# Latent-attention layer with gated feed-forward: the norm of the first projection issued one step later, and the transposes of the output projection issued ahead of the layer norm

### What is the reference?

```python
q_a = hidden_states @ q_a_w.T                      # 2048 -> 1536
q = rmsnorm(q_a, q_a_ln_w) @ q_b_w.T               # -> 16 heads of 128 + 64
ckv_full = hidden_states @ kv_a_w.T                # 2048 -> 512 + 64
ckv, k_pe_raw = (ckv_full[..., :512], ckv_full[..., 512:])
kv = rmsnorm(ckv, kv_a_ln_w) @ kv_b_w.T
q_pe = q_pe * cos + rotate_half(q_pe) * sin
k_pe = k_pe * cos + rotate_half(k_pe) * sin
scores = jnp.einsum('bhqd,bhkd->bhqk', query, key_s) * SCALE
probs = softmax(where(causal, scores, -inf))
attn = jnp.einsum('bhqk,bhkd->bhqd', probs, v)
return attn.reshape(B, S, H * VD) @ o_w.T
...
x = _layernorm(x + attention(x))
g = xf @ gate_w.T * gate_s
u = xf @ up_w.T * up_s
x = _layernorm(x + (silu(g) * u) @ down_w.T * down_s)
```

### What does the change do?

In the first stage the norm and rotary work of a tile is no longer issued right behind the tile's matmuls, but one tile later, behind the transposes of the next tile and the casts of the x after it, just ahead of the transposes back. Within it, the statistics of pQA and pCKV are computed side by side, and the rotary part comes last. The three matmul loops over d become one, with a single signal at the end. In the output projection the transposes of the tile before are issued between the tile's matmuls and its add, instead of behind its apply; TensorE's own order stays as it was there.

```diff
--- before.py
+++ after.py
@@ -354,16 +354,45 @@
                 gctr = 0
                 pend_epi = None
 
-                def emit_a1_epi(pi, pt, pqa_mm, kpe_mm, ckv_mm):
+                def emit_a1_epi(pi, pt, pmm):
                     nonlocal pqa_free, pckv_free, pkpe_free
                     P.w("scalar", sAct, sAct.n)
-                    P.w("scalar", tMM, pqa_mm)
+                    P.w("scalar", tMM, pmm)
                     P.op("scalar", lambda e: e.activation(
                         junk[:, 0:QL], pQA[:], AF.Square,
                         accum_out=stats[:, 0:1]), inc=sAct)
                     sq_qa = sAct.n
+                    P.op("scalar", lambda e: e.activation(
+                        junk[:, 1536:1536 + LAT], pCKV[:], AF.Square,
+                        accum_out=stats[:, 3:4]), inc=sAct)
+                    sq_ckv = sAct.n
+                    P.w("vector", sAct, sq_qa)
+                    P.op("vector", lambda e: e.tensor_scalar(
+                        stats[:, 1:2], stats[:, 0:1], rql[:], EPS_RMS,
+                        op0=ALU.mult, op1=ALU.add), inc=vStat)
+                    P.w("vector", sAct, sq_ckv)
+                    P.op("vector", lambda e: e.tensor_scalar(
+                        stats[:, 4:5], stats[:, 3:4], 1.0 / LAT, EPS_RMS,
+                        op0=ALU.mult, op1=ALU.add), inc=vStat)
+                    P.w("vector", vStat, vStat.n)
+                    P.op("vector", lambda e: e.reciprocal(stats[:, 1:2], stats[:, 1:2]), inc=vStat)
+                    P.op("vector", lambda e: e.reciprocal(stats[:, 4:5], stats[:, 4:5]), inc=vStat)
+                    P.w("scalar", vStat, vStat.n)
+                    P.op("scalar", lambda e: e.activation(
+                        stats[:, 2:3], stats[:, 1:2], AF.Sqrt), inc=sAct)
+                    P.op("scalar", lambda e: e.activation(
+                        stats[:, 5:6], stats[:, 4:5], AF.Sqrt), inc=sAct)
+                    P.w("scalar", sAct, sAct.n)
+                    P.op("scalar", lambda e, pi=pi: e.activation(
+                        rq_tm[pi][:], pQA[:], AF.Copy,
+                        scale=stats[:, 2:3]), inc=sAct)
+                    pqa_free = (sAct, sAct.n)
+                    P.op("scalar", lambda e, pi=pi: e.activation(
+                        ckv_tm[pi][:], pCKV[:], AF.Copy,
+                        scale=stats[:, 5:6]), inc=sAct)
+                    pckv_free = (sAct, sAct.n)
                     P.w("vector", dC1, tm_ld)
-                    P.w("vector", tMM, kpe_mm)
+                    P.w("vector", tMM, pmm)
                     P.op("vector", lambda e: e.tensor_copy(kpe_sc[:], pKPE[:]), inc=vE)
                     pkpe_free = (vE, vE.n)
                     P.w("vector", vE, vE.n)
@@ -377,43 +406,7 @@
                     P.w("vector", vE, vE.n)
                     P.op("vector", lambda e: e.tensor_add(
                         kpe_bf[:], kpe_r1[:], kpe_r2[:]), inc=vE)
-                    kpe_done = vE.n
-                    P.w("vector", sAct, sq_qa)
-                    P.op("vector", lambda e: e.tensor_scalar(
-                        stats[:, 1:2], stats[:, 0:1], rql[:], EPS_RMS,
-                        op0=ALU.mult, op1=ALU.add), inc=vStat)
-                    P.w("vector", vStat, vStat.n)
-                    P.op("vector", lambda e: e.reciprocal(stats[:, 1:2], stats[:, 1:2]), inc=vStat)
-                    r_qa = vStat.n
-                    P.w("scalar", vStat, r_qa)
-                    P.op("scalar", lambda e: e.activation(
-                        stats[:, 2:3], stats[:, 1:2], AF.Sqrt), inc=sAct)
-                    P.w("scalar", sAct, sAct.n)
-                    P.op("scalar", lambda e, pi=pi: e.activation(
-                        rq_tm[pi][:], pQA[:], AF.Copy,
-                        scale=stats[:, 2:3]), inc=sAct)
-                    pqa_free = (sAct, sAct.n)
-                    P.w("scalar", tMM, ckv_mm)
-                    P.op("scalar", lambda e: e.activation(
-                        junk[:, 1536:1536 + LAT], pCKV[:], AF.Square,
-                        accum_out=stats[:, 3:4]), inc=sAct)
-                    sq_ckv = sAct.n
-                    P.w("vector", sAct, sq_ckv)
-                    P.op("vector", lambda e: e.tensor_scalar(
-                        stats[:, 4:5], stats[:, 3:4], 1.0 / LAT, EPS_RMS,
-                        op0=ALU.mult, op1=ALU.add), inc=vStat)
-                    P.w("vector", vStat, vStat.n)
-                    P.op("vector", lambda e: e.reciprocal(stats[:, 4:5], stats[:, 4:5]), inc=vStat)
-                    r_ckv = vStat.n
-                    P.w("scalar", vStat, r_ckv)
-                    P.op("scalar", lambda e: e.activation(
-                        stats[:, 5:6], stats[:, 4:5], AF.Sqrt), inc=sAct)
-                    P.w("scalar", sAct, sAct.n)
-                    P.op("scalar", lambda e, pi=pi: e.activation(
-                        ckv_tm[pi][:], pCKV[:], AF.Copy,
-                        scale=stats[:, 5:6]), inc=sAct)
-                    pckv_free = (sAct, sAct.n)
-                    return kpe_done
+                    return vE.n
 
                 def emit_a1_tr(pi, pt, pkpe_done):
                     nonlocal gctr
@@ -488,7 +481,8 @@
                         x_cast_t[t + 1] = load_cast(
                             x_hbm[(t + 1) * 128:(t + 2) * 128, :], x_tm_bf[ni], 0, D)
                     if pend_epi is not None:
-                        emit_a1_tr(*pend_epi)
+                        kd = emit_a1_epi(*pend_epi)
+                        emit_a1_tr(pend_epi[0], pend_epi[1], kd)
                     P.w("tensor", cW, a1_w)
                     P.w("tensor", vE, x_fm_done)
                     P.wf("tensor", pqa_free)
@@ -501,28 +495,21 @@
                                 pQA[:, j * 512:(j + 1) * 512],
                                 x0fm_t[i][:, d * 128:(d + 1) * 128],
                                 qa_w_bf[:, d * QL + j * 512:d * QL + (j + 1) * 512],
-                                start=st, stop=sp),
-                                inc=(tMM if (sp and j == 2) else None))
-                    pqa_mm = tMM.n
-                    for d in range(DC):
-                        st, sp = (d == 0), (d == DC - 1)
+                                start=st, stop=sp))
+                        P.op("tensor", lambda e, i=i, d=d, st=st, sp=sp: e.matmul(
+                            pCKV[:], x0fm_t[i][:, d * 128:(d + 1) * 128],
+                            kva_w_bf[:, d * KVA:d * KVA + LAT],
+                            start=st, stop=sp))
                         P.op("tensor", lambda e, i=i, d=d, st=st, sp=sp: e.matmul(
                             pKPE[:], x0fm_t[i][:, d * 128:(d + 1) * 128],
                             kva_w_bf[:, d * KVA + LAT:d * KVA + KVA],
                             start=st, stop=sp), inc=(tMM if sp else None))
-                    kpe_mm = tMM.n
-                    for d in range(DC):
-                        st, sp = (d == 0), (d == DC - 1)
-                        P.op("tensor", lambda e, i=i, d=d, st=st, sp=sp: e.matmul(
-                            pCKV[:], x0fm_t[i][:, d * 128:(d + 1) * 128],
-                            kva_w_bf[:, d * KVA:d * KVA + LAT],
-                            start=st, stop=sp), inc=(tMM if sp else None))
                     a1_mm = tMM.n
                     x0_free[i] = (tMM, a1_mm)
-                    kd = emit_a1_epi(i, t, pqa_mm, kpe_mm, a1_mm)
-                    pend_epi = (i, t, kd)
-
-                emit_a1_tr(*pend_epi)
+                    pend_epi = (i, t, a1_mm)
+
+                kd = emit_a1_epi(*pend_epi)
+                emit_a1_tr(pend_epi[0], pend_epi[1], kd)
                 a1_done_v = vE.n
                 kpe_hi_done = 0
 
@@ -981,6 +968,9 @@
                             start=st, stop=sp),
                             inc=(tMM if (sp and j == 3) else None))
                 op_mm = tMM.n
+                if pend_tr is not None:
+                    emit_x1_transposes(*pend_tr)
+                    pend_tr = None
                 P.w("vector", tMM, op_mm)
                 P.w("vector", dGs[i], x_ld)
                 P.wf("vector", x2_free)
@@ -1023,8 +1013,6 @@
                     op0=ALU.subtract, op1=ALU.mult), inc=vE)
                 x1tm_done = vE.n
                 x2_free = (vE, x1tm_done)
-                if pend_tr is not None:
-                    emit_x1_transposes(*pend_tr)
                 pend_tr = (t, i, x1tm_done)
             emit_x1_transposes(*pend_tr)
```

### What did one profiled run look like?

The page is one execution under the profiler, slowest core; times in us unless marked ns, Lnnn a source line. Parts: engine busy times, 40 slices in busy tenths (PEclk is TensorE's granted clock), DMA queues, the critical chain, the costliest instruction groups (busy, mean ns, idle before and its releaser), DMA issues.

```text
span 5401.7 us, 67269 instructions; the slowest of 8 cores (5364.7 to 5401.7 us)
## 1 busy us (share of the span) xinstructions
PE 3807.6 (70%) x20050; PEld 1834.1 (34%) x20400; DVE 1915.2 (35%) x4134; ACT 1614.0 (30%) x3184; POOL 325.8 (6%) x581
## 2 busy tenths in 40 slices
PE   0566677666666666665465599985999599859996
PEld 0233232233333333333122244442444244424443
DVE  2223224444444444443223333323332333223323
ACT  0111100055555545454100033222332233223322
POOL 0000000000000000000000011111111111111111
PEclk9877788778787778787677799998999799989998
DMA  4211120000000000002401098767987588759975
GB/s 124 56 40 40 53 68 27 22 9 5 9 5 9 7 9 5 9 1 56 109 32 39 29 283 276 253 216 213 278 272 250 189 281 282 242 185 285 286 254 180
DMA packets 207284, 673.47 MB, mean 125 GB/s; under 512 B 30240, under 2 KB 30752, under 8 KB 202848
## 3 DMA queue, kind: packets, MB, share of 16 engines
q1 hardware_dynamic: 120528, 340.64, 19.9%
q0 software_dynamic: 78928, 310.68, 18.2%
q10 hardware_dynamic: 7488, 17.83, 1.1%
HBM read 652.01 MB, written 16.78 MB: 124 GB/s over the span
## 4 chain that ended last, share of the span: by engine, by line
PE 35%; DMA 31%; DVE 12%; issue 11%; ACT 9%; another core or an unknown queue 1%; DVEq 1%; SPq 0%; ACTq 0%; POOL 0%; POOLq 0%
DMA stg_gp<-up_l 19%; PE pD L1187 6%; DMA stg_gp<-down_c 5%; PE pPT L597 5%; PE pOP L977 5%; PE pQA L500 4%; ACT Ebuf L882 3%; PE pO L831 3%; ACT PTsb L854 3%; PE pPT L847 2%; DVE ubf L244 2%; PE pS L794 2%; DMA stage<-ow_l 2%; PE pS L805 2%; DVE stats L812 1%
## 5 line engine op out<-in xcount | busy, mean ns | idle before, releaser
L1107 PE MATMUL pG<-OX,gbf 128*128 128x512 bf16 x2760 | 639.7, 382 | 130.5 <-ACT gbf L235 127.8
L1116 PE MATMUL pU<-OX,ubf 128*128 128x512 bf16 x2756 | 638.4, 382 | 124.8 <-DVE ubf L244 121.3
L1187 PE MATMUL pD<-h_fm,dbf 128*128 128x512 bf16 x2756 | 623.9, 383 | 82.4 <-DVE dbf L244 74.3
L244 DVE CAST ubf<-stg_gp 128x1024 bf16<-128x1024 f32 x352 | 244.6, 695 | 857.8 <-DMA stg_gp<-up_l 830.6
L831 PE MATMUL pO<-PTsb,vtm 128*128 128x128 bf16 x2176 | 240.3, 240 | 314.4 <-ACT PTsb L854 308.8
L1107 PEld LDWEIGHTS pG<-OX,gbf 128*128 128x128 bf16 x2816 | 277.3, 99 | 464.4 <-issue 137.7
L1116 PEld LDWEIGHTS pU<-OX,ubf 128*128 128x128 bf16 x2816 | 269.2, 98 | 482.1 <-issue 181.9
L1187 PEld LDWEIGHTS pD<-h_fm,dbf 128*128 128x128 bf16 x2816 | 272.8, 98 | 421.1 <-issue 122.0
L854 ACT CAST PTsb<-pPT 128x512 bf16<-128x512 f32 (+3 forms) x640 | 313.3, 525 | 269.5 <-PE pPT L847 268.2
L1129 ACT ACTIVATE sig<-pG,gates_sb 128x512 bf16<-128x512 f32 x176 | 121.0, 687 | 870.6 <-DVE tmid L1134 633.6
L882 ACT ACTIVATE Ebuf<-pS,stats 128x512 bf16<-128x512 f32 (+3 forms) x512 | 314.7, 622 | 207.1 <-DVE stats L873 202.8
(11 more groups left out here) (133 smaller groups left out, 3631.6 us busy)
## 6 DMA issues: line engine op xcount, KB each, us to landing
stg_gp<-up_l POOLq DMA_DIRECT2D x352, 512.0 KB, 6.1
stg_sy<-gate_l SPq DMA_DIRECT2D x352, 512.0 KB, 6.2
stg_sy<-down_c SPq DMA_DIRECT2D x128, 512.0 KB, 5.3
stg_gp<-down_c POOLq DMA_DIRECT2D x128, 512.0 KB, 5.1
stg_sy<-down_c SPq DMA_DIRECT2D x64, 384.0 KB, 6.3
stg_gp<-down_c POOLq DMA_DIRECT2D x64, 384.0 KB, 4.5
stage<-x SPq DMA_DIRECT2D x64, 256.0 KB, 3.4
xst<-x POOLq DMA_DIRECT2D x16, 1024.0 KB, 5.1
```

What stands on the lines that cost most here:

```text
L244: e.tensor_copy(d[:, a:a + cc], tiles[i][:, 0:cc]), inc=cP)
L1107: P.op("tensor", lambda e, wi=wi, d=d, gc0=gc0: e.matmul(pG[wi][:], gbf[wi][:, d * 128:(d + 1) * 128], OX[:, d * S + gc0:d * S + gc0 + 512 ...
L1116: P.op("tensor", lambda e, wi=wi, d=d, gc0=gc0: e.matmul(pU[wi][:], ubf[wi][:, d * 128:(d + 1) * 128], OX[:, d * S + gc0:d * S + gc0 + 512 ...
L1187: P.op("tensor", lambda e, di=di, hh=hh, jj=jj, ii=ii: e.matmul(pD[di][:], dbf[hh][:, jj * 128:(jj + 1) * 128], h_fm[:, ii * 512:(ii + 1) ...
```

### What were the times without the change?

| | before |
|---|---|
| time, median of 2 runs | 5474.6 us (5469.35 to 5479.85) |
| the profiled execution's own time | 5403.29 us |
| its span (slowest core, core 0) | 5401.7 us |
| TensorE busy | 70% of the span |
| VectorE, ACT busy | 35%, 30% |
| mean granted TensorE clock, cores | 0.863 to 0.867 |
| granted clock, 163 to 627 us (the first stage's tiles) | 0.80 |
| granted clock, 2700 to 3100 us (the output projection's tiles) | 0.73 |
| TensorE's wait for the evictions of the x1tm transposes, in all | 186.8 us, 49 times |
| ACT's copy of pQA, of pCKV | 1.54 us, 0.69 us |

### Did it help?

The edit saved 0.73% of the run time.

The changed kernel takes 5396.54 us (median of 32 runs) where the kernel before takes 5444.39 us (median of 31): a ratio of 0.9927, 95% interval 0.9898 to 0.9956, so 0.7% faster, about 40 us. The medians are over all runs, while every ratio here compares only runs in which no half of the chip ran at a lower granted clock than the other; of the kernel with the projection's half alone, one run of four is of that kind. In the profiled run of the changed kernel core 2 took 5426.7 us, as its stretch behind the last pOP matmul lasted 2405.8 us and not 2316.1 us as on core 0.

What follows compares the result with a forecast made beforehand. VectorE's order at tile boundaries, not TensorE, was taken to bound both loops. The projection's 84 us saved against the first stage's 44 us lost gave net -40 us, with 10 us more for the clock: 5425 us, range 5380 to 5460.

Steps and rivals of the forecast that it cites:

- The projection's pause, forecast as 14 x 6.0 = 84 us less: Output projection: evictions ahead of the add let each tile's matmuls start 6.0 us earlier, 84 us less over 14 tiles.
- The mis-sized term: Output projection: a shorter pause may keep the clock up, saving up to 2 us a tile more; counted as 10 us.
- The first stage, forecast as 15 x 2.9 = 44 us more: First stage: the norm behind the casts puts the matmul start at +15.0 instead of 12.1 us, 2.9 us more a tile.
- The merged matmul loop costs zero: First stage: merging the matmul loops keeps columns and weight loads, so it changes the time by zero.
- The way to the other side: First stage: late copies drop the clock and expose KPE's weight loads, over 6 us a tile, 90 us, giving 5480 us.

### Why was the prediction right?

- **The main cause of the measured outcome.** The kernel is faster because the output projection's evictions of the tile before (VectorE's copies of its transposes out of PSUM) stand ahead of the add on VectorE, which shortens TensorE's pause between two tiles' matmuls. On core 0 the pause fell from 14.32 to 7.67 us and the projection from 527.9 to 431.0 us, and with this half put in alone the projection took 430.7 us and the profiled run 5300.9 us beside 5393 and 5406 us of the kernel before. The first stage gives a little under half of it back, 42.9 us from its first to its last matmul (433.4 to 476.3 us), because the copies and transposes that TensorE waits for were moved behind casts that wait for a DMA. The two loops together make 54.0 us on core 0, and 54.0 us as the mean of seven cores. The ratio of 0.9927 is 40 us, and these seven cores' spans fell by 43.7 us: some 10 us were lost outside the two loops, in no stretch that an experiment isolates, and their cause stays open.
- **The projection's pause, forecast as 14 x 6.0 = 84 us less: right, a little small.** It measured 14 x 6.65 = 93 us. The mechanism was exactly VectorE's order: in both kernels TensorE has the transposes of the tile before queued ahead of the next matmuls, and in the kernel before they waited for an eviction that VectorE ran only behind the layer norm's apply. The Trainium skill, "TensorE: Matmul & The Clock Gate", section "Architectural detail: the array is 16× 32×32, not 1× 128×128", says that VectorE and ACT are strict first-in first-out while TensorE can pull weight loads ahead. The rows agree: in the kernel before, an eviction (L962) whose transposes had been done since 2801.3 us ran at 2810.76 us, behind the apply (L1021):

```profile
2800.90 0.39 PE L955 MATMUL pTR<-cI,x1tm 128*128 128x128 bf16 x4
...
2809.50 1.34 DVE L1021 TENSOR_SCALAR x1tm<-x,stats 128x2048 bf16<-128x2048 f32 x1 [0.47 <-ACT stats L1017]
2810.76 0.68 DVE L962 CAST OX<-pTR 128x512 bf16<-128x512 f32 x1
...
2811.59 0.58 PE L955 MATMUL pTR<-cI,x1tm 128*128 128x128 bf16 x4 [10.30 <-DVE OX L962]
```

- **The mis-sized term: 10 us counted for a clock that stays up before the projection's matmuls.** The sum came out right, but not for that reason; this part was luck. The matmuls of a tile take 16.16 us before and 16.23 us after. These are windows of the kernel before and, from 2761.60 on, of the kernel after (from:to, length, TensorE's busy us, instructions, granted clock, DMA share, GB/s), with a pause (before, its end) and the matmuls behind it:

```profile
2811.59:2815.02 3.43, 1.54 (x13) 0.50 0.00 0
2815.02:2820.40 5.38, 5.38 (x15) 0.50 0.00 0
...
2761.60:2769.20 7.60, 1.63 (x19) 0.90 0.00 1
2769.20:2774.00 4.80, 4.80 (x12) 0.50 0.59 218
2774.00:2785.50 11.50, 11.45 (x53) 0.98 0.00 0
```

  The granted clock of the changed kernel's core 0 was 0.90 through a pause, and then 0.50, the 1.2 GHz level, for the first 4.8 us of the matmuls, much as before. TensorE idles 3.14 us for the add just ahead of the matmuls, and the clock is down when they start. What the better clock in the pause did give is in the transposes: four of them took 0.38 us instead of 0.58, so the groups pace at 1.33 us instead of 1.53, which is 0.6 us of each pause. So what stood in for the 10 us was 9 us more from the pauses (14 x 0.65) and 5.0 us less waiting for the first tile's weight casts (54.7 to 49.7 us on core 0), less 1 us for the slower matmuls. The weight casts are no gain of the change: this wait was anything from 42.0 to 56.2 us in the profiled runs, whatever the kernel.
- **The first stage, forecast as 15 x 2.9 = 44 us more: right in the sum, by two errors that cancel.** It measured 42.9 us. The pause itself grew by 3.52 us and not 2.9, and the matmuls behind it became 0.66 us shorter a tile, a term that the prediction didn't have; TensorE spent 2.9 us of a tile's matmuls at the granted clock of 0.50 where it was 3.8 us before, and 11.0 us of the pause where it was 7.1. The place of the growth was named rightly: the casts end 7.9 us behind the first transpose, as forecast (8.0), and from there to the first matmul it takes 7.3 us where it took 2.9 us before. Moving the casts behind the norm gave 26 us back (450.2 us). With x staged in four buffers, so that no cast waits, the stage took 427.4 us, 49 us less; but the kernel before has the same DMA wait and was not run with four buffers, so this is the price of the wait to the changed kernel and not the share of it in the loss.
- **"The merged matmul loop costs zero": right, but only in this place.** With the three loops put back, the stage took 477.5 us where the changed kernel takes 476.3. The prediction did not see what the late signal would do without the move of the norm: with the merged loop alone, in the kernel before, the stage took 495.2 us instead of 433.4.
- **The way to the other side did not come.** It asked for over 6 us a tile in the first stage from a lower clock and exposed weight loads; the pause grew 3.5 us and the matmul part shrank.

### What carries over to other kernels?

Where an engine executes in the order of its list, write for each loop what stands ahead of the one operation that lets TensorE go on, and put the cheap release (here 5 us of evictions) ahead of the long chain that nobody waits for (here 7.1 us of layer norm behind the add). The same rule read the other way: an operation that others wait for must not stand behind one that waits for a DMA, unless that DMA has a buffer early enough to have landed; two more staging buffers were worth 49 us in the changed kernel. Read the pause between tiles tile by tile, and cost every move by what it now stands behind. Measure a stage between marks that the change doesn't move: here the last matmul of one kind moved by 3.5 us when the loops were merged.

### What did the runs show of the hardware?

The clock's part was not as expected. The granted clock was 0.90 over a pause with short transposes in it and still 0.50 for the first 4.8 us of the matmuls behind 3.14 us of idle time; before, the end of the pause had 0.50, and so had the matmuls behind it for their first 5.4 us. As means over 14 tiles of the projection on core 0, the clock was at 0.50 for 11.2 us of a pause before and 1.7 us after, and for 4.9 and 5.1 us of the matmuls behind it. Halving the pause thus did nothing for the matmuls. The Trainium skill, "TensorE: Matmul & The Clock Gate", section "Part 1: The HAM clock gate (the "warmup" mystery)", has the same two levels, 1.2 and 2.4 GHz, with the lower one after an idle stretch; the 0.50 and 0.98 of the windows agree.

In the first stage the matmuls of a tile took 15.49 to 16.42 us among these kernels, and this did not go with the length of the pause: 15.49 us behind a pause of 15.16 us (the changed kernel), 16.42 us behind 12.49 us (the casts moved behind the norm), but 16.40 us behind 15.54 us (the merged loop alone). It went with what TensorE did between its last long wait in the pause and the matmuls. With 4.0 us of transposes there the matmuls had 2.9 us at 0.50 (the changed kernel), with 3.6 us they had 3.2 us (four staging buffers), and with 2.1 us they had 3.8 to 4.4 us (the kernel before, the casts behind the norm, the merged loop alone). The stretches with transposes are read from one tile of each, the times at 0.50 are means of 14. Only the sum of pause and matmuls tells what a change in such a pause is worth.
